# Causal mask of a fused attention block: one mask product for each PSUM bank in place of one for each head

## The chip, the cores and the metric

The kernel runs on one core of one Trainium2 chip. The metric is the device time of one execution in microseconds. Before the change the median of three runs is 605.62 us (605.59 to 606.1).

## The reference

The input x has 4 batches of 1024 tokens with 128 channels. A spectral layer (in effect a fixed 128x128 matrix), an attention layer with 16 heads of 8 channels that share one key and one value head, and the spectral layer again are each added to x, each on a layernorm of it:

```python
x = x + 0.5 * ffn(layernorm(x))
x = x + attn(layernorm(x))
x = x + 0.5 * ffn(layernorm(x))

# attn
latent = x @ Wc_down
q = (latent @ Wq_up).reshape(Bsz, Tlen, 16, 8)
k, v = split(latent @ Wkv_up)                        # 8 channels each
att = einsum('bthd,bsd->bhts', q, k) / sqrt(8)
att = where(tril(ones((Tlen, Tlen))), att, -inf)     # the causal mask
att = softmax(att, axis=-1)
y = einsum('bhts,bsd->bthd', att, v).reshape(Bsz, Tlen, C)
return y @ Wc_proj
```

## The kernel before

**Units and sweeps.** Attention is cut into 16 units (4 batches x 4 groups of 4 heads), and each unit is swept twice. Both sweeps are issued from one program whose order of items is written ahead by a planner (class `Plan`), with estimated costs of its own; each engine walks the same list. The planner's cost table is not touched, so items follow each other as before.

**Sweep 1** finds the largest score of each query. `sweep1` (lines 704 to 729) fills one of three PSUM banks `s1p` with query rows x key columns: a block of 128 queries (`tb`, 0 to 7) against a piece of up to 512 keys (`width`), for as many heads side by side as fit (`heads`, at most 4; at most 2 for the first block). Each head is one product (line 724) that contracts over 72 rows. The last 128 columns of a head whose piece ends on the diagonal need the triangle; a second product (line 727) adds it, `causal16` as weights and `ident16` as moving operand, 128 columns. VectorE then reduces the bank to maxima (line 1037). In a unit the tiles on the diagonal are: widths 128 (2 tiles of 2 heads), 256 (2 of 2), 384 (4 of 1), 512 (4 of 1), and for the second half 128 (1 of 4), 256 (2 of 2), 384 (4 of 1), 512 (4 of 1).

**Sweep 2** makes the scores transposed, 128 keys x up to 512 queries, with the maximum subtracted (75 rows), in one of three banks `st`. `scores` (lines 739 to 754) puts one head into a bank where the width `w` is over 256 and two where it is 256 or 128 (`per`). Keys on the diagonal (`ki >= 4 * c`) get a mask product for each head (line 752: `ident16` as weights, `causal16` moving, 128 columns). In a unit each of the two query halves has four such key blocks, of widths 512, 384, 256 and 128. ScalarE takes the exponent of the whole bank into `probs` (line 868). `values` (line 774) multiplies by the values into `o_ps`, four heads side by side in strips of 32 rows.

**Around them.** The same TensorE also does the transposes and projections of prologue and epilogue (lines 650, 655, 685, 694, 702) and, where the planner expects it to wait, runs of filler products into a free bank (line 760, `warm`, 4 products of 128 columns each). TensorE waits for a free bank on `s1_free` (three tiles back) and on `exp_done`. Each tile of either sweep signals its reader once, at its last product.

Of the kernel before, what the change touches and what calls it, by code (L numbers as in the profile page):

```python
# [10 lines left out]
P = 128  # L11
# [7 lines left out]
ROWS = PARTS * PARTS * HD  # L19
# [87 lines left out]
def max_count(u, part):  # L107

    before = sum(2 if v in HALVED else 1 for v in range(u % SLOTS, u, SLOTS))
    return 16 * (before + (part + 1 if u in HALVED else 1))  # L110
# [15 lines left out]
def start_items():  # L126

    out = [("do", "ln1a", 0), ("do", "ln1b", 0), ("do", "ln1a", 1)]
    out += [("job", "zT", 0), ("post", "zT", 0), ("do", "ln1b", 1), ("fill", 10), ("job", "ffn", 0), ("job", "zT", 1), ("post", "zT", 1)]
    out += [("fill", 6), ("job", "ffn", 1), ("post", "ffn", 0), ("do", "ln2a", 0), ("do", "ln2b", 0)]  # L130
    out += [("fill", 24), ("job", "z2T", 0), ("post", "z2T", 0), ("post", "ffn", 1), ("do", "ln2a", 1)]
    out += [("fill", 8), ("job", "q", 0), ("post", "q", 0), ("job", "kv", 0), ("post", "kv", 0), ("fill", 20)]
    out += [("job", "kT", 0), ("post", "kT", 0), ("do", "ln2b", 1), ("job", "z2T", 1), ("post", "z2T", 1)]
    return out
# [283 lines left out]
def macaron_program(nc, x, w_down, w_q, w_kv, w_proj, w_real, w_imag, bias, consts, out):  # L418
# [6 lines left out]
    start = start_items()  # L425
# [3 lines left out]
    with ctx:  # L429
        def sb(name, shape, dt=f32):  # L430
            return ctx.enter_context(nc.sbuf_tensor(name, shape, dt))
# [11 lines left out]
        ident16 = sb("ident16", [P, P], bf16)  # L443
        ones16 = sb("ones16", [P, P], bf16)
        causal16 = sb("causal16", [P, P], bf16)
# [11 lines left out]
        k_sb = sb("k_sb", [ROWS_ALL, B, T], bf16)  # L457
# [164 lines left out]
        def _(pe):  # L622
            seen = counter()
            mm = nc.tensor.matmul
# [81 lines left out]
            def sweep1(n, u, t):  # L706

                tb, lo, width, h0, heads, diagonal = S1[t]
                b, slot = u // GROUPS, u % SLOTS
                queries, at = q_sb[0:ROWS, slot, tb // TILES, :, :], P * (tb % TILES)  # L710
                if t == 0:
                    if u == 0:
                        pe.wait_ge(q_direct, 16 * PARTS * PARTS)
                    else:
                        pe.wait_ge(q_loaded[slot][0], 16 * (u // SLOTS) + (16 if slot else 0))
                    pe.wait_ge(k_ready, 2 * b + 1)
                if t == N1_HALF:
                    pe.wait_ge(k_ready, 2 * b + 2)
                    pe.wait_ge(q_loaded[slot][1], 16 * (u // SLOTS + 1))
                if n >= 3:  # L720
                    pe.wait_ge(s1_free, n - 2)
                ps = s1p[n % 3]
                for e in range(heads):
                    last = mm(ps[:, e * width:(e + 1) * width], queries[:, h0 + e, at:at + P],  # L724
                              k_sb[0:ROWS, b, lo:lo + width], start=True, stop=not diagonal)
                    if diagonal:
                        last = mm(ps[:, (e + 1) * width - P:(e + 1) * width], causal16[:, :],  # L727
                                  ident16[:, :], start=False, stop=True)
                last.then_inc(s1_ready, 1)

            exps = [0]
# [1 line left out]
            def exp_until(n):  # L733

                if n > exps[0]:
                    pe.wait_ge(exp_done, n)
                    exps[0] = n

            def scores(n):
                s, h0, per = ST[n]  # L740
                _, u, c, ki, w, first = GROUP[s]
                b, slot = u // GROUPS, u % SLOTS
                if ki == 0 and h0 == 0:
                    pe.wait_ge(max_loaded[slot], max_count(u, c))
                exp_until(n - 2)
                ps = st[n % 3]
                for e in range(per):
                    last = mm(ps[:, e * w:(e + 1) * w], k_sb[0:ROWS_MAX, b, P * ki:P * ki + P],  # L748
                              q_sb[0:ROWS_MAX, slot, c, h0 + e, first:BLK],
                              start=True, stop=ki < 4 * c)  # L750
                    if ki >= 4 * c:
                        last = mm(ps[:, e * w:e * w + P], ident16[:, :], causal16[:, :],  # L752
                                  start=False, stop=True)
                last.then_inc(st_ready, 1)

            def warm(n):
# [21 lines left out]
            for item in start + plan:  # L778
                if item[0] == "s1":
                    sweep1(*item[1:])  # L780
                elif item[0] == "st":
                    scores(item[1])
                elif item[0] == "fill":
                    fill(item[1])
                elif item[0] == "warm":
                    warm(item[1])
                elif item[0] == "pv":
                    values(item[1])
                elif item[0] == "job":
                    job(*item[1:])  # L790
# [398 lines left out]
```

## Time and profile before

| | |
|---|---|
| device time, median of three runs | 605.62 us |
| the three runs | 605.59, 605.62, 606.1 us |
| the profiled execution, first to last instruction | 606.1 us (its device time reads the same, as the highest of the three runs does) |
| TensorE busy (PE) | 578.7 us, 95% |
| VectorE busy (DVE) | 477.9 us, 79% |
| ScalarE busy (ACT) | 383.4 us, 63% |
| GpSimd busy (POOL) | 106.7 us, 18% |
| products of TensorE | 5101, of which 1024 are mask products |

How to read it: a product's own duration in the profile (219 ns for 128 columns) covers its way through the array and overlaps the next ones, so the busy time of TensorE is not a count of columns. What a product costs in a dense stretch is the distance from its start to the next start, which the chain of waits shows as the length of its piece.

### The profile page before, as it was taken

How to read it: one execution, taken by the hardware profiler on the slowest of the kernel's cores; microseconds unless marked ns; L12 is line 12 of the kernel's file. 1: busy time of each engine (PE TensorE's matmuls, PEld its weight loads, DVE VectorE, ACT ScalarE, POOL GpSimd, SP SyncE). 2: the span in 40 equal slices, each digit the busy share in tenths (PEclk: the TensorE clock that was granted, in tenths of full speed). 3: DMA queues.
4: the chain of work that ended last, by engine and by line, in shares of the span. 5: the costliest groups of instructions: out<-in, count | busy, mean ns of one | idle time of the engine just before them, and what ended most of it. 6: DMA issues, size and time to landing. Idle time of an engine off the chain costs nothing.

```text
span 606.1 us, 13190 instructions
## 1 busy us (share of the span) xinstructions
PE 578.7 (95%) x5101; PEld 325.6 (54%) x5101; DVE 477.9 (79%) x1186; ACT 383.4 (63%) x834; POOL 106.7 (18%) x383
## 2 busy tenths in 40 slices
PE   7867999999999999999999999999999999999998
PEld 6754664645454555555464645555555545553347
DVE  3747698988899899997989899988788979874113
ACT  2323227685677487785778685867585776767851
POOL 4203031020021242210212314100003030101200
PEclk7769599999999999999999999999999999998999
DMA  6011101000100110011000110111000100000000
GB/s 182 4 60 55 80 18 46 3 21 21 68 23 21 30 40 21 19 49 40 22 21 21 48 38 4 38 49 40 6 38 3 38 3 18 3 2 2 18 1 19
DMA packets 16977, 18.67 MB, mean 31 GB/s; under 512 B 2427, under 2 KB 14555, under 8 KB 16915
## 3 DMA queue, kind: packets, MB, share of 16 engines
q1 hardware_dynamic: 16243, 17.47, 8.7%
q8 instruction: 40, 0.66, 0.4%
q10 hardware_dynamic: 672, 0.36, 0.2%
q14 instruction: 22, 0.18, 0.1%
HBM read 11.90 MB, written 5.24 MB: 28 GB/s over the span
## 4 chain that ended last, share of the span: by engine, by line
PE 84%; ACT 7%; DVE 5%; issue 2%; DMA 1%; POOL 0%; ACTq 0%; SPq 0%; DVEq 0%
PE o_ps L774 22%; PE s1p L724 21%; PE st L748 20%; PE st L752 5%; PE s1p L727 5%; PE misc L655 4%; ACT probs L868 4%; PE st L760 2%; PE misc L650 2%; ACT z L850 2%; DVE mx_pair L1037 1%; PE misc L685 1%; DMA wkv<-in_w_kv 1%; DVE mx L1037 1%; ACTq L826 0%
## 5 line engine op out<-in xcount | busy, mean ns | idle before, releaser
L868 ACT ACTIVATE probs<-st 128x512 f32<-128x512 f32 (+2 forms) x640 | 311.5, 565 | 146.7 <-PE st L752 99.8
L1037 DVE TENSOR_REDUCE mx_pair<-s1p 128x1 f32<-128x512 f32 (+3 forms) x432 | 261.1, 660 | 40.8 <-PE s1p L724 25.2
L724 PE MATMUL s1p<-k_sb,q_sb 72*128 72x512 bf16 (+3 forms) x768 | 226.0, 334 | 4.2 <-issue 3.1
L748 PE MATMUL st<-q_sb,k_sb 75*128 75x512 bf16 (+3 forms) x768 | 221.3, 330 | 4.5 <-ACT probs L868 2.2
L774 PE MATMUL o_ps<-probs,v_sb 128*32 128x512 f32 (+3 forms) x1536 | 145.0, 495 | 0.0
L1037 DVE TENSOR_REDUCE mx<-s1p 128x2 f32<-128x256 f32 (+2 forms) x192 | 104.2, 594 | 22.5 <-PE s1p L727 21.4
L724 PEld LDWEIGHTS s1p<-k_sb,q_sb 72*128 72x128 bf16 x768 | 74.9, 100 | 81.6 <-DVE mx_pair L1037 25.2
L748 PEld LDWEIGHTS st<-q_sb,k_sb 75*128 75x128 bf16 x768 | 74.1, 98 | 73.6 <-ACT probs L868 28.6
L752 PE MATMUL st<-causal,ident 128*128 128x128 bf16 x512 | 102.5, 221 | 0.0
L727 PE MATMUL s1p<-ident,causal 128*128 128x128 bf16 x512 | 101.8, 223 | 0.0
L774 PEld LDWEIGHTS o_ps<-probs,v_sb 128*32 128x32 f32 x1536 | 40.2, 109 | 68.3 <-issue 60.3
L752 PEld LDWEIGHTS st<-causal,ident 128*128 128x128 bf16 x512 | 50.7, 99 | 13.3 <-issue 1.4
L727 PEld LDWEIGHTS s1p<-ident,causal 128*128 128x128 bf16 x512 | 51.2, 100 | 10.1 <-issue 0.7
L850 ACT ACTIVATE z<-x_sb,shift,rstd 128x128 f32<-128x128 f32 x96 | 39.7, 499 | 17.9 <-DVE shift L924 14.1
L935 DVE STREAM_TRANSPOSE o_turned<-o_sb 128x512 f32<-128x512 f32 x32 | 22.5, 702 | 16.0 <-ACT o_sb L877 16.0
L1123 POOL CAST m_parts<-mx 128x32 bf16<-128x32 f32 x14 | 3.0, 211 | 173.2 <-DVE mx L1046 173.2
L760 PE MATMUL st<-ident 128*128 128x128 bf16 x440 | 30.7, 220 | 0.0
L760 PEld LDWEIGHTS st<-ident 128*128 128x128 bf16 x440 | 26.8, 98 | 3.0 <-issue 0.5
L905 DVE BATCH_NORM_STATS2 stats<-x_sb 128x6 f32<-128x128 f32 x96 | 20.6, 276 | 6.6 <-DMA x_sb<-in_x 6.4
L877 ACT COPY o_sb<-o_ps 128x512 f32<-128x512 f32 x32 | 18.9, 592 | 10.3 <-PE o_ps L774 10.0
L1095 POOL TENSOR_SCALAR shift<-mv 128x4 f32<-128x4 f32 x20 | 4.4, 222 | 116.4 <-DVE rstd L913 116.4
L1086 POOL TENSOR_TENSOR x2b<-x_sb,bias_half 128x512 f32<-128x512 f32 x8 | 10.2, 1274 | 81.2 <-DVE dve_dot L899 81.2
(115 smaller groups left out, 366.5 us busy)
## 6 DMA issues: line engine op xcount, KB each, us to landing
q_sb<-q_parts_dram SPq DMA_DIRECT2D x31, 288.0 KB
q_parts_dram<-q_parts SPq DMA_DIRECT2D x24, 128.0 KB
x_sb<-in_x SPq DMA_DIRECT2D x8, 256.0 KB, 4.6
out<-out_sb SPq DMA_DIRECT2D x8, 256.0 KB, 2.3
q_sb<-mT SPq DMA_DIRECT2D x14, 24.0 KB
const<-in_consts SPq DMA_DIRECT2D x1, 320.0 KB, 5.0
q_sb<-q_parts SPq DMA_DIRECT2D x5, 32.0 KB
q_sb<-q_parts ACTq DMA_DIRECT2D x4, 32.0 KB
```

Source lines behind the costliest of these rows:

```text
L655: last = mm(misc_of[at][:, n * width:(n + 1) * width], lhs[:, n * P:(n + 1) * P], rhs, start=True, stop=True)
L724: last = mm(ps[:, e * width:(e + 1) * width], queries[:, h0 + e, at:at + P], k_sb[0:ROWS, b, lo:lo + width], start=True, stop=not diagonal)
L727: last = mm(ps[:, (e + 1) * width - P:(e + 1) * width], causal16[:, :], ident16[:, :], start=False, stop=True)
L748: last = mm(ps[:, e * w:(e + 1) * w], k_sb[0:ROWS_MAX, b, P * ki:P * ki + P], q_sb[0:ROWS_MAX, slot, c, h0 + e, first:BLK], start=True, st ...
L752: last = mm(ps[:, e * w:e * w + P], ident16[:, :], causal16[:, :], start=False, stop=True)
L760: mm(st[n % 3][:, e * P:(e + 1) * P], ident16[:, :], ident16[:, :], start=True, stop=True)
L774: last = mm(o_ps[32 * h:32 * h + 32, first:BLK], v_sb[:, b, ki, :], probs[:, s % PROBS, h, 0:w], start=(ki == 0), stop=(ki == 4 * c + 3))
L850: ins = nc.scalar.activation(dst[:, t, :], x_sb[j][:, t, :], ACT.Identity, bias=shift[n, m][:, t:t + 1], scale=rstd[n, m][:, t:t + 1])
L868: nc.scalar.activation(probs[:, s % PROBS, h0:h0 + per, 0:w], st[n % 3][:, 0:per * w].rearrange("p (e w) -> p e w", e=per), ACT.Exp, scale ...
L905: ins = v.bn_stats(stats[ln][:, t, :], src[:, t, :])
L935: v.transpose(o_turned[c][:, g, :, :].rearrange("p n c -> p (n c)"), o_sb[n % 2][:, :]).then_inc(o_seen, 1)
L1037: v.tensor_reduce(dst, s1p[n % 3][:, 0:heads * width].rearrange("p (e w) -> p e w", e=heads), axis=AX.X, op=ALU.max, negate=True).then_inc ...
```

## The change

The scores of all heads of a bank are written first. Only the first of them carries the start flag (`start=e == 0`). Then, on the diagonal, one mask product covers all heads of the bank: its output is the 128 columns of each head that hold the triangle (strips, `width` or `w` columns apart), and its moving operand is the one 128-column matrix, read once for each head by a step of zero. Weights and moving matrix are the ones of before. Where a bank holds one head the instructions are as before.

```diff
@@ sweep1
                 for e in range(heads):
                     last = mm(ps[:, e * width:(e + 1) * width], queries[:, h0 + e, at:at + P],
-                              k_sb[0:ROWS, b, lo:lo + width], start=True, stop=not diagonal)
-                    if diagonal:
-                        last = mm(ps[:, (e + 1) * width - P:(e + 1) * width], causal16[:, :],
-                                  ident16[:, :], start=False, stop=True)
+                              k_sb[0:ROWS, b, lo:lo + width], start=e == 0, stop=not diagonal)
+                if diagonal:
+                    last = mm(ps[:, 0:heads * width].rearrange("p (e w) -> p e w", e=heads)[:, :, width - P:width],
+                              causal16[:, :], ident16[:, :].unsqueeze(1).broadcast_to([P, heads, P]),
+                              start=False, stop=True)
                 last.then_inc(s1_ready, 1)
@@ scores
                 for e in range(per):
                     last = mm(ps[:, e * w:(e + 1) * w], k_sb[0:ROWS_MAX, b, P * ki:P * ki + P],
                               q_sb[0:ROWS_MAX, slot, c, h0 + e, first:BLK],
-                              start=True, stop=ki < 4 * c)
-                    if ki >= 4 * c:
-                        last = mm(ps[:, e * w:e * w + P], ident16[:, :], causal16[:, :],
-                                  start=False, stop=True)
+                              start=e == 0, stop=ki < 4 * c)
+                if ki >= 4 * c:
+                    last = mm(ps[:, 0:per * w].rearrange("p (e w) -> p e w", e=per)[:, :, 0:P], ident16[:, :],
+                              causal16[:, :].unsqueeze(1).broadcast_to([P, per, P]), start=False, stop=True)
                 last.then_inc(st_ready, 1)
```

TensorE, the four-head tile of sweep 1 late in the program, between sweep-2 work and a projection (`s1p1` is bank 1 of sweep 1). Before:

```order
L748 MATMUL st1<-q_sb,k_sb 128x384
L752 MATMUL st1<-causal16,ident16 128x128
L724 MATMUL s1p1<-k_sb,q_sb 128x128
L727 MATMUL s1p1<-ident16,causal16 128x128
...
L650 MATMUL misc<-const,z3 128x128 x4
```

Between the rows marked by dots the pair of rows ahead of them stands three more times. With the change:

```order
L749 MATMUL st1<-q_sb,k_sb 128x384
L753 MATMUL st1<-causal16,ident16 128x128
L724 MATMUL s1p1<-k_sb,q_sb 128x128 x4
L727 MATMUL s1p1<-ident16,causal16 128x512
L650 MATMUL misc<-const,z3 128x128 x4
```

The four mask products of 128 columns have become one of 512, behind the last head; what stands on either side is as it was.

TensorE, a little later, the two-head tiles of sweep 2 (`st2`, `st0` and `st1` are its banks), widths 256 and 128. Before:

```order
L748 MATMUL st2<-q_sb,k_sb 128x256
L752 MATMUL st2<-causal16,ident16 128x128
...
L748 MATMUL st0<-q_sb,k_sb 128x256
L752 MATMUL st0<-causal16,ident16 128x128
...
L724 MATMUL s1p2<-k_sb,q_sb 128x512
L748 MATMUL st1<-q_sb,k_sb 128x128
L752 MATMUL st1<-causal16,ident16 128x128
...
L724 MATMUL s1p0<-k_sb,q_sb 128x512
```

Where dots stand the pair ahead of them comes once more. With the change:

```order
L749 MATMUL st2<-q_sb,k_sb 128x256 x2
L753 MATMUL st2<-causal16,ident16 128x2x128
L749 MATMUL st0<-q_sb,k_sb 128x256 x2
L753 MATMUL st0<-causal16,ident16 128x2x128
L724 MATMUL s1p2<-k_sb,q_sb 128x512
L749 MATMUL st1<-q_sb,k_sb 128x128 x2
L753 MATMUL st1<-causal16,ident16 128x256
L724 MATMUL s1p0<-k_sb,q_sb 128x512
```

Each bank's two mask products have become one of 256 columns. For heads of 256 columns its output is two strips with a gap between them (2x128); for heads of 128 columns the strips touch (256).

In the whole program the mask products go from 1024 to 752. 512 stay as they are; 224 pairs (96 in sweep 1, 128 in sweep 2) and 16 fours (sweep 1) become one product each. Of these 240 merged products, 128 write strips with a gap between them and 112 write one unbroken stretch. No other engine's instructions change.

## Rows read from the trace of the kernel before

**Rows 1.** The page's busy time by engine, and its granted clock in 40 slices.
```profile
PE 578.7 (95%) x5101; PEld 325.6 (54%) x5101; DVE 477.9 (79%) x1186; ACT 383.4 (63%) x834; POOL 106.7 (18%) x383
PEclk7769599999999999999999999999999999998999
```

**Rows 2.** The chain that ended last, share of the span by engine, and by line.
```profile
PE 84%; ACT 7%; DVE 5%; issue 2%; DMA 1%; POOL 0%; ACTq 0%; SPq 0%; DVEq 0%
PE o_ps L774 22%; PE s1p L724 21%; PE st L748 20%; PE st L752 5%; PE s1p L727 5%; PE misc L655 4%; ACT probs L868 4%; PE st L760 2%; PE misc L650 2%; ACT z L850 2%; DVE mx_pair L1037 1%; PE misc L685 1%; DMA wkv<-in_w_kv 1%; DVE mx L1037 1%; ACTq L826 0%
```

**Rows 3.** Groups by form: count, busy us and mean ns; then idle us before.
```profile
L752 PE MATMUL st<-causal,ident 128*128 128x128 bf16 x512 | 102.5, 221 | 0.0
L727 PE MATMUL s1p<-ident,causal 128*128 128x128 bf16 x512 | 101.8, 223 | 0.0
L748 PE MATMUL st<-q_sb,k_sb 75*128 75x256 bf16 x128 | 28.1, 278 | 0.3
```

**Rows 4.** Chain in order of time, a dense stretch at 302: start us, length us, piece.
```profile
302.02 0.06 PE s1p L727
302.08 0.16 PE st L748
...
304.86 0.06 PE st L748
304.92 0.06 PE st L752
...
305.27 0.06 PE st L752
305.33 0.22 PE s1p L724
```

**Rows 5.** The same view, the last 15 us: filler (L760) and f32 transposes (L650).
```profile
591.55 8.71 PE st L760 x156
600.26 0.44 PE misc L650 x4
```

**Rows 6.** The same view, 55 to 65 us.
```profile
57.22 3.12 issue
60.34 1.44 PE s1p L724 x3
...
63.48 0.11 PE s1p L724
63.59 0.11 PE s1p L727
...
64.34 0.43 PE s1p L724
```

**Rows 7.** By stretch, L727, then L752: us, PE busy (count), PEld, granted clock, DMA.
```profile
0.00:58.40 58.40, 7.43 (x32) 3.73 (x32) 0.80 0.25 75
58.40:72.00 13.60, 2.19 (x8) 1.18 (x8) 0.53 0.19 78
72.00:550.00 478.00, 92.15 (x472) 46.28 (x472) 1.00 0.08 26
...
0.00:58.40 58.40, 1.10 (x5) 0.49 (x5) 0.80 0.25 75
58.40:72.00 13.60, 3.23 (x11) 1.62 (x11) 0.53 0.19 78
72.00:550.00 478.00, 91.88 (x464) 45.46 (x464) 1.00 0.08 26
550.00:606.00 56.00, 6.31 (x32) 3.15 (x32) 0.96 0.04 11
```

**Rows 8.** The chain by line, 72 to 550 us.
```profile
by line: PE o_ps L774 25.1%; PE s1p L724 24.8%; PE st L748 22.4%; PE st L752 5.5%; PE s1p L727 5.3%; PE misc L655 4.2%; ACT probs L868 3.6%; DVE mx_pair L1037 1.8%; ACT z L850 1.4%; PE misc L650 1.4%; issue 1.4%; PE misc L685 0.9%; PE misc 
```

**Rows 9.** Waits of TensorE's weight loads, 72 to 550 us: total us, times, longest us.
```profile
PEld s1p L724 <- DVE mx_pair L1037: 25.1, 76, 0.8
...
PEld st L748 <- ACT probs L868: 14.8, 51, 0.5
...
PEld s1p L724 <- DVE mx L1037: 6.8, 13, 0.8
```

## The prediction

> **What bounds the kernel now.** I read four views, from the coarse to the fine. The page's busy times [rows 1] name TensorE, 95% busy, with VectorE at 79% and ScalarE at 63%. That share overlaps itself, so the chain of waits has to confirm it, and it does [rows 2]: 84% of the chain lies on TensorE, 7% on ScalarE, 5% on VectorE. The two mask lines, L752 and L727, hold about 5% each, so the change works on 10% of a path that does bind. Next come the groups by form [rows 3]: 512 mask products in either sweep, at 221 and 223 ns. Those are latencies. What a product costs in a dense stretch is the length of its piece in the chain, and that is where the sum starts [rows 4].
>
> In the dense stretch the chain goes from 302.02 to 305.33 us in 32 pieces: 15 masks of 128 columns, 5 score products of 512, 4 of 384, 4 of 256 and 4 of 128, together 7552 columns. At the full clock of 2.4 GHz, which the profile grants there [rows 1], the columns alone take 7552 / 2.4 = 3147 ns. The pieces took 3310. The remaining 163 ns are 5.1 ns for each product: a fixed part on top of its columns. The eight products of 128 columns from 304.86 to 305.33 say the same, 58.75 ns each against 53.3 for the columns [rows 4]. The filler, where 156 products follow each other with one matrix on both sides and nobody to wait for, took 8.71 us [rows 5], 55.8 ns each, a fixed part of 2.5 ns.
>
> **What the change removes.** No column. A merged mask product streams 128 columns for each of its heads, as the separate ones did. What goes is 1024 - 752 = 272 products with their weight loads. The weight loads lie beside the products: in the stretch of [rows 4] every product changes its weights, and still a 128-column product comes each 58.75 ns. So a removed product gives back its fixed part and nothing else.
>
> Worked out for a pair of heads at full clock: before, four products (head, mask, head, mask) with 4 x 5.1 = 20.4 ns of fixed parts; after, three. With 5.1 for each of the three the pair gives back 5.1 ns. There is one new neighbourhood, though, a head's product directly behind another into the same bank, with no mask and no signal between. The trace has no such place among the scores. The filler is the nearest row [rows 5], at 2.5 ns. With it the pair costs 2.5 + 5.1 + 5.1 = 12.7 and gives back 7.7 ns. For sweep 2 I take 7.7, since there the two heads share their weights (the same 128 keys), as the filler's products do. For sweep 1, where each head brings its own weights, I take 5.1.
>
> - Sweep 2: 128 pairs x 7.7 = 0.99 us (5.1 each: 0.65).
> - Sweep 1: 96 pairs x 5.1 = 0.49 us (7.7 each: 0.74).
> - Sweep 1, 16 fours: three products fewer, 15.3 ns each = 0.24 us (with 2.5 between heads 40.8 - 17.7 = 23.1: 0.37).
> - Sum 1.72 us, ends 1.39 and 2.10.
>
> **What of it lies on the path.** Three discounts. Up to 58.4 us the first units wait for the loads and the way of the queries through DRAM: 37 masks lie there [rows 7], ahead of a 3.12 us wait that no product sets [rows 6]. They count nothing. From 58.4 to 72 us TensorE runs at 1.2 GHz. It had stood idle for that wait. Eight products of 128 columns there took 63.48 to 64.34 us, 107 ns each [rows 6], and 128 / 1.2 = 106.7, so there is no fixed part to save. The 19 masks of that stretch [rows 7] count nothing either. From 72 to 550 us there are 936 masks [rows 7]; the chain holds 5.5% + 5.3% of 478 us = 51.6 us of mask pieces [rows 8], and 936 x 58.75 ns is 55.0, so 94% of them are on the chain. In the remaining ones TensorE waits for a bank: 46.7 us of such waits of its weight loads, in 140 places of at most 0.8 us [rows 9], and what is saved just ahead of one is waited off. The last 32 masks I take as the middle ones. So (936 + 32) x 0.94 / 1024 = 0.89 of the sum counts: 1.72 x 0.89 = **1.5 us**, with ends 1.2 and 1.9.
>
> The edits that cost nothing: the start flag on the first head alone adds and removes no instruction. The signal to VectorE or ScalarE still sits on the bank's last product; it comes 5 to 23 ns sooner, and nothing new waits. SP's and GpSimd's queues are untouched. Late next, where TensorE gets faster, is ScalarE's exponent, 3.6% of the middle chain [rows 8] and idle for a third of the time [rows 1]: it takes a few of the nanoseconds, and that is in the 0.89.
>
> **The unknown: a stepped pattern.** No product in the trace reads its moving operand with a step of zero between runs, or writes two strips with a gap. Nothing excludes that it starts its second run late, nor that it starts it without loss. The lower bound of the cost is nil, since the run inside is 128 neighbours, as in every product here. The upper bound comes from the row of products that stream slower than bf16: the f32 transposes, 0.44 us for four of 128 columns [rows 5], 110 ns each, 54 more than the filler's. If all 512 strips of the 240 merged products went at that pace, the cost would be 512 x 0.89 x 54 = 24.6 us. I take nil: in nature the strips are nearest to the 128-column masks that they replace.
>
> The Trainium skill, Advanced Engine Details and Errata (Memory Cachelines), speaks against this change: it says that any non-contiguous access pattern in PSUM slows matmuls significantly, and that each two consecutive elements should be neighbours for the best throughput. The second half is kept here; the first, taken at its word, would hit the merged products with a gap. No row of this trace shows either.
>
> The Trainium skill, TensorE: Matmul & The Clock Gate (Back-to-back issue gap), gives a warm product N / 2.4 + 2.5 ns. The filler agrees to the tenth [rows 5], the scores and masks do not, at 5.1 [rows 4]. The measurement decides; by the page's figure the estimate would be 272 x 0.89 x 2.5 = 0.6 us.
>
> **The rivals.** The measurement of this kernel can tell 0.2%, 1.2 us, from no change.
>
> - **A, the fixed part stays.** The 2.6 ns between the filler's 2.5 and the scores' 5.1 could belong to the tile (its wait, its signal, the change of bank), not to the product. Then removing products returns 2.5 ns each: 272 x 0.89 x 2.5 = 0.6 us, 605.0. For it: every score product in the trace has a wait or a signal within two products. Against it: inside a pair the head-to-mask pieces have neither, and the eight in a row show no short ones [rows 4]. The Trainium skill's figure above (TensorE: Matmul & The Clock Gate) would come out as this case. That the change doesn't do what it says, because the array takes each strip as a product of its own, gives 605.6 by the same route. So does a saving that the 140 bank waits take whole [rows 9].
> - **B, slower: the stepped patterns stall.** Place: the second and later run of each merged product, above all in the 128 with a gap. Price: at the f32 pace for those 128 alone 256 x 0.89 x 54 = 12.3 us, 605.6 - 1.5 + 12.3 = 616.4; for all 240, 628.7. It decides from (1.5 + 1.2) / (240 x 0.89) = 12.6 ns for each merged product. For it: no row shows such a pattern. Against it: the pattern breaks once in 128 columns. The rule on PSUM's cachelines in the Trainium skill, quoted above (Advanced Engine Details and Errata), would make this case.
> - **C, the clock.** TensorE's granted clock falls where it has stood idle [rows 6]; after the 3.12 us wait it cost 13.6 us at half clock. The change leaves that wait alone, but a stretch at the lower level may begin or end elsewhere, in either direction, by some 1 to 2 us (605.6 to 606 if longer, 602.5 to 603 if shorter). The three runs, 0.5 us apart, show little of it.
>
> **How the numbers follow.** The forecast, 1.2 to 1.9 us gained: 0.53. A in its forms (604.5 to 605.7): 0.33. B: 0.07, most of it at small prices. C: 0.04 longer, 0.03 shorter. The sum is made against the profiled execution, 606.1 - 1.5 = 604.6; the median of the runs stands 0.5 us under it, so the predicted median is 605.6 - 1.5 = 604.1. The range for 8 in 10 goes from 603.2 to 606.1. It takes in the upper end of the gain with some clock, all of A and the mild side of C, and leaves out B's larger prices. Where the forecast holds, its own range is 603.7 to 604.4. Faster by over 0.2% is the forecast from 1.2 us up and C's shorter side: 0.53. Slower: nearly all of B and little of C: 0.08. Within: 0.39.
>
> **What would show it.** In the profile after: 4829 products on TensorE, 368 masks in sweep 1 and 384 in sweep 2. The merged masks of 256 columns last about 278 ns, like a score product of 256 [rows 3], gap or no gap; over 330 would be rival B. In the dense stretch a merged pair's piece is 0.11 us, that of a four 0.22. A head directly behind a head of 128 columns would show 55.8 ns if the filler is the right neighbour in sweep 2, 58.75 if not. The chain's two mask lines fall by little, from 5% and 5%, as the columns stay. The stretch at 1.2 GHz from 58.4 to 72 us stands where it stood; if it moved, the comparison holds that too. The prediction is wrong if the time rises, or if the fixed part of the remaining products grows as their number falls.

## The result and the profile after

The changed kernel takes 601.16 us (median of 7 runs, 600.25 to 605.23) against 605.59 us (7 runs, 604.57 to 606.1): ratio 0.995, 95% interval 0.9926 to 0.9974. A second set on another occasion gives 601.32 (12 runs) against 606.58 (29): 0.992, 0.9894 to 0.9946. The forecast was 604.1, with a range down to 603.2. The direction held and the size did not: 4.4 us in place of 1.5. (The later runs list span and device time together, 1.8 us apart. By that the profiled execution of before, 606.1 us of span, had a device time near 607.9, and the equal 606.1 among the three device times named ahead of the prediction is another execution's; this is worked out, not recorded.)

The page of the changed kernel, busy time by engine, granted clock in 40 slices, and the chain by engine and line, to set beside [rows 1, 2]:

```profile
span 598.5 us, 12646 instructions
PE 570.8 (95%) x4829; PEld 311.2 (52%) x4829; DVE 477.7 (80%) x1186; ACT 382.7 (64%) x834; POOL 105.7 (18%) x383
PEclk8879899999999999999999999999999999998999
PE 83%; ACT 7%; DVE 5%; issue 2%; DMA 1%; POOL 0%; ACTq 0%; SPq 0%; DVEq 0%
PE o_ps L775 22%; PE s1p L724 21%; PE st L749 20%; PE st L753 5%; PE s1p L727 4%; ACT probs L869 4%; PE misc L655 4%; PE st L761 2%; DVE mx_pair L1038 2%; ACT z L851 2%; PE misc L650 2%; PE misc L685 1%; DMA wkv<-in_w_kv 1%; DVE mx L1038 1%; ACTq L827 0%
```

The 272 products are gone (5101 to 4829), TensorE is as much the bound as before, and the first slices of the clock row read 8 8 7 9 8 9 where they read 7 7 6 9 5 9. The clock row, not the busy times, is where most of the gain of this pair of executions lies.

The masks by form, beside a score product of 256 columns (changed kernel: count, busy us, mean ns, idle before):

```profile
L753 PE MATMUL st<-causal,ident 128*128 128x128 bf16 x256 | 56.5, 221 | 0.0
L753 PE MATMUL st<-causal,ident 128*128 128x256 bf16 x128 | 34.6, 273 | 0.0
L749 PE MATMUL st<-q_sb,k_sb 75*128 75x256 bf16 x128 | 24.3, 273 | 0.3
L727 PE MATMUL s1p<-ident,causal 128*128 128x512 bf16 x16 | 6.3, 397 | 0.0
```

A merged mask of 256 columns lasts 273 ns in the mean, as a plain product of 256 columns does, though half of the 128 in the second row write two strips with a gap and all read with a step of zero. From its start to the next product's start it is 112 ns in the median, with the gap or without. The stepped pattern costs nothing. The Trainium skill's rule on non-contiguous patterns (Advanced Engine Details and Errata, Memory Cachelines) does not show for a pattern that breaks once in 128 elements.

The chain of the changed kernel, a dense stretch, for the place of the pieces (start us, length us), beside [rows 4]:

```profile
301.21 0.33 PE s1p L724 x4
301.54 0.22 PE s1p L727
...
303.96 0.22 PE s1p L724 x2
304.18 0.11 PE s1p L727
304.29 0.17 PE st L749
```

A pair's mask takes 0.11 us there and a four's 0.22, as expected. The forecast also named the head directly behind a head: where it has 128 columns it takes 55 ns to the next start in the median (77 such places in sweep 1, 56 in sweep 2), where every head of 128 columns in before takes 58. The starts are recorded in whole ns.

Now the clock. Busy time by stretch of the two kernels, behind the wait that stands in [rows 6] (stretch, length, busy and count of PE, PEld, DVE, ACT, POOL, granted clock, DMA share, GB/s). Before:

```profile
48.00:59.20 11.20, 8.42 (x90) 5.39 (x87) 8.83 (x27) 3.58 (x9) 4.87 (x19) 1.00 0.14 45
59.40:72.80 13.40, 12.46 (x60) 8.43 (x60) 7.44 (x12) 4.26 (x9) 0.00 (x0) 0.50 0.19 79
73.00:80.00 7.00, 7.00 (x90) 4.24 (x91) 6.82 (x23) 0.59 (x1) 2.52 (x13) 1.00 0.17 67
```

Changed:

```profile
48.00:57.20 9.20, 6.89 (x69) 4.06 (x66) 7.35 (x20) 3.10 (x8) 3.89 (x15) 1.00 0.13 44
57.40:64.00 6.60, 5.52 (x22) 3.10 (x23) 3.97 (x7) 2.29 (x5) 0.00 (x0) 0.50 0.19 78
64.20:72.00 7.80, 7.74 (x82) 4.64 (x80) 7.02 (x22) 2.75 (x6) 0.42 (x2) 1.00 0.20 81
```

In both TensorE stands idle near 57 us and its clock then falls from 2.4 to 1.2 GHz (1.00 to 0.50). Before it stays there for 13.7 us, in the changed kernel for 6.8. The wait itself, in the chain of the changed kernel, is little shorter (3.12 us in [rows 6]):

```profile
55.64 0.06 PE st L753
55.70 2.77 issue
58.48 1.44 PE s1p L724 x3
```

To part the span, I follow two marks that both programs have: the first value product (line 774 of before) and a late one, the start of the same group of value products in both. The order of time in the two profiles (start us, busy us, engine, line), before and then changed:

```profile
72.91 0.64 PE L774 MATMUL o_ps<-probs,v_sb 128*32 128x512 f32 x4
...
538.24 0.64 PE L774 MATMUL o_ps<-probs,v_sb 128*32 128x512 f32 x4
```

```profile
67.68 0.64 PE L775 MATMUL o_ps<-probs,v_sb 128*32 128x512 f32 x4
...
531.11 0.64 PE L775 MATMUL o_ps<-probs,v_sb 128*32 128x512 f32 x4
```

| stretch | before | changed | gained |
|---|---|---|---|
| start to the end of the wait | 60.34 | 58.48 | 1.9 us |
| end of the wait to the first value product | 12.57 | 9.20 | 3.4 us |
| first to the late value product | 465.33 | 463.43 | 1.9 us |
| the rest | 67.9 | 67.4 | 0.5 us |
| span | 606.1 | 598.5 | 7.6 us |

The third row is the forecast's mechanism: over 465 us that are free of low-clock stretches in both profiles it gives 1.9 us, as the upper end had it. The second row is the shorter stretch at 1.2 GHz: 6.8 us less of it, at half speed, is 3.4 us. The first goes with the clock of the loading phase: ahead of the wait before had 23.9 us at half clock and the changed kernel 13.7. The profiled pair stands further apart (7.6) than the medians (4.4), since low-clock stretches vary from run to run. How much of them is the change's doing was the question for the runs.

### The profile page after: what moved, and what is told of

Its sections match the earlier page's. It is cut to its first block, busy times and chain, and to the rows that moved or that the text cites. A ratio compares the mean times of both kernels' runs of the same rounds, so it can differ in the third digit from the quotient of the medians.

```text
span 598.5 us, 12646 instructions
## 1 busy us (share of the span) xinstructions
PE 570.8 (95%) x4829; PEld 311.2 (52%) x4829; DVE 477.7 (80%) x1186; ACT 382.7 (64%) x834; POOL 105.7 (18%) x383
## 4 chain that ended last, share of the span: by engine, by line
PE 83%; ACT 7%; DVE 5%; issue 2%; DMA 1%; POOL 0%; ACTq 0%; SPq 0%; DVEq 0%
PE o_ps L775 22%; PE s1p L724 21%; PE st L749 20%; PE st L753 5%; PE s1p L727 4%; ACT probs L869 4%; PE misc L655 4%; PE st L761 2%; DVE mx_pair L1038 2%; ACT z L851 2%; PE misc L650 2%; PE misc L685 1%; DMA wkv<-in_w_kv 1%; DVE mx L1038 1%; ACTq L827 0%
## 5 line engine op out<-in xcount | busy, mean ns | idle before, releaser
L724 PE MATMUL s1p<-k_sb,q_sb 72*128 72x512 bf16 (+3 forms) x768 | 216.9, 331 | 4.0 <-issue 2.8
L749 PE MATMUL st<-q_sb,k_sb 75*128 75x512 bf16 (+3 forms) x768 | 214.0, 328 | 4.2 <-ACT probs L869 1.9
L724 PEld LDWEIGHTS s1p<-k_sb,q_sb 72*128 72x128 bf16 x768 | 70.1, 100 | 85.1 <-DVE mx_pair L1038 27.3
L749 PEld LDWEIGHTS st<-q_sb,k_sb 75*128 75x128 bf16 x768 | 71.3, 98 | 80.0 <-ACT probs L869 30.1
L753 PE MATMUL st<-causal,ident 128*128 128x128 bf16 (+1 forms) x384 | 91.1, 238 | 0.0
L727 PE MATMUL s1p<-ident,causal 128*128 128x128 bf16 (+2 forms) x368 | 89.1, 243 | 0.0
L753 PEld LDWEIGHTS st<-causal,ident 128*128 128x128 bf16 x384 | 37.5, 98 | 9.1 <-issue 0.8
L727 PEld LDWEIGHTS s1p<-ident,causal 128*128 128x128 bf16 x368 | 36.3, 99 | 7.9
L1087 POOL TENSOR_TENSOR x2b<-x_sb,bias_half 128x512 f32<-128x512 f32 x8 | 10.2, 1273 | 80.4 <-DVE dve_dot L900 80.4
```

The costliest lines, as they stand in the source:

```text
L727: last = mm(ps[:, 0:heads * width].rearrange("p (e w) -> p e w", e=heads)[:, :, width - P:width], causal16[:, :], ident16[:, :].unsqueeze( ...
L753: last = mm(ps[:, 0:per * w].rearrange("p (e w) -> p e w", e=per)[:, :, 0:P], ident16[:, :], causal16[:, :].unsqueeze(1).broadcast_to([P, ...
```

## The experiments

Two theories stood at the outset: 1, the products give 2 us and the clock behind the wait the rest; 2, the merged products give it all. In what follows "time at half clock" of a run is (1 - mean granted clock) x 2 x span; for the profiled execution of before it is (1 - 0.966) x 2 x 606.1 = 41 us.

**before_again: the kernel before, once more.**

> The kernel before, unchanged, for its spread and its clock in every run. Theory 1 (the change saves some 2 us in TensorE's products and the rest of the 4.4 us is how long TensorE stays at 1.2 GHz after its wait near 57 us): spans and granted clocks vary together here too, and runs at a clock of 0.98 would be near 601 us of span. Theory 2 (the merged products alone gain 4 to 5 us): the times stay within 604.5 to 606.1 us of device time and the clock doesn't matter.

606.31 us (12 runs, 602.32 to 608.14); ratio 1.0009, 0.9987 to 1.003. Its runs and all runs of before that were made beside the experiments, 111 in all, have a mean span of 604.2 +- 0.2 us and 33.1 +- 0.5 us at half clock (the spread given is that of the mean). The one run at a clock of 0.983 has a span of 600.5, the twelve runs' other spans 603.7 to 606.3. Time and clock go together, as theory 1 has it, and a kernel's span moves by 7 us with nothing changed (600.5 to 607.9 us). Over the 111 runs a us more at half clock goes with 0.26 +- 0.02 us more span. That it is not 0.5 may lie in the loading phase, which holds a part of that time: there 10.2 us less of it went with 1.9 us in the profiled pair.

**before_warm and after_warm: filler in the wait.** Ahead of the wait for the second half of unit 0's queries, TensorE multiplies into the sweep-1 bank that is free. The two waits of before are moved behind the filler:

```diff
+                if n >= 3:
+                    pe.wait_ge(s1_free, n - 2)
+                ps = s1p[n % 3]
                 if t == N1_HALF:
+                    if u == 0:
+                        for e in range(44):
+                            mm(ps[:, (e % 4) * P:(e % 4 + 1) * P], ident16[:, :], ident16[:, :],
+                               start=True, stop=True)
                     pe.wait_ge(k_ready, 2 * b + 2)
                     pe.wait_ge(q_loaded[slot][1], 16 * (u // SLOTS + 1))
```

> The kernel before, with 44 filler products of 128 columns placed into the free sweep-1 bank in the wait near 57 us, where TensorE stands idle for 3.1 us. Theory 1: the clock no longer falls to 1.2 GHz after the wait; the stretch of 13.6 us at half clock shrinks or goes, and the time falls by 4 to 6 us to about 600 us. Theory 2: the time stays at 605 us, since that stretch was no bound. Output as in the reference, only filler is added.

> The changed kernel with the same 44 filler products. Theory 1: it is 2.0 us (1.5 to 2.5) faster than before_warm, about 598 us, and spreads less than the changed kernel did (600.3 to 605.2). Theory 2: it stays 4 to 5 us faster than before_warm.

before_warm: 600.37 us, ratio 0.9923 (0.9901 to 0.9945). after_warm: 597.71 us, 0.9871 (0.984 to 0.9903). The stretch at half clock is gone, and the first value product comes at 67.40 us in place of 72.91 (before_warm, by stretch as above, and its first and late value product in order of time):

```profile
0.00:56.00 56.00, 42.82 (x371) 35.24 (x372) 33.58 (x143) 13.63 (x33) 16.84 (x44) 0.79 0.25 76
56.00:72.00 16.00, 15.20 (x167) 10.00 (x165) 12.24 (x30) 8.06 (x18) 0.62 (x3) 1.00 0.20 79
```

```profile
67.40 0.64 PE L778 MATMUL o_ps<-probs,v_sb 128*32 128x512 f32 x4
...
532.85 0.64 PE L778 MATMUL o_ps<-probs,v_sb 128*32 128x512 f32 x4
```

after_warm:

```profile
66.29 0.64 PE L779 MATMUL o_ps<-probs,v_sb 128*32 128x512 f32 x4
...
529.64 0.64 PE L779 MATMUL o_ps<-probs,v_sb 128*32 128x512 f32 x4
```

Between the marks before_warm takes 465.45 us, as before did (465.33), and after_warm 463.35: 2.1 us for the merging. The medians stand 2.7 us apart, the mean spans 2.6 +- 0.6. Theory 2 is out: with the clock held up at that place the change is worth some 2 to 2.7 us, not 4 to 5. With 597.7 us, 1.3% under the kernel before, after_warm is also the fastest kernel of the study.

The chain of before_warm, where the profile of before has only "issue", names what the wait is for, the queries' way back from DRAM:

```profile
52.87 0.77 SPq L581
53.63 0.04 issue
53.67 6.43 DMA q_sb<-q_parts_dram
```

**order_warm: the order without the merging** (on top of before_warm; sweep 2 alike):

```diff
                 for e in range(heads):
                     last = mm(ps[:, e * width:(e + 1) * width], queries[:, h0 + e, at:at + P],
-                              k_sb[0:ROWS, b, lo:lo + width], start=True, stop=not diagonal)
-                    if diagonal:
+                              k_sb[0:ROWS, b, lo:lo + width], start=e == 0, stop=not diagonal)
+                if diagonal:
+                    for e in range(heads):
                         last = mm(ps[:, (e + 1) * width - P:(e + 1) * width], causal16[:, :],
-                                  ident16[:, :], start=False, stop=True)
+                                  ident16[:, :], start=False, stop=e == heads - 1)
```

> As before_warm, but the mask products of a bank stand behind all of its heads, still one for each head, with the start flag on the first head alone: the change's order and flags without its merging. Theory 1: as before_warm within 0.5 us, since the number of products is the same; if the order alone gives 3 ns for each head ahead of a mask, up to 1 us faster. Rival: the gain is in the order, then it is 1.5 to 2 us faster than before_warm.

600.69 us (8 runs), as before_warm; but the marks resolve more than the medians:

```profile
67.34 0.64 PE L780 MATMUL o_ps<-probs,v_sb 128*32 128x512 f32 x4
...
531.56 0.64 PE L780 MATMUL o_ps<-probs,v_sb 128*32 128x512 f32 x4
```

464.22 us against 465.45: the order alone gives 1.23 of the 2.10 us, without one product less, somewhat over what theory 1 allowed it. What it takes away are turns between products of 72 or 75 rows and of 128: two in a pair, six in a four, 224 x 2 + 16 x 6 = 544, of which 0.89 count, so 2.5 ns for a turn. Two other things change at such a turn in the merged tiles, the start flag and whether the bank was just written. The kept traces part them. From a product's start to the next start, median in ns, between the two marks, where the next is a bf16 product too:

| product | behind one with other rows | behind one with the same rows |
|---|---|---|
| before, score of 512 columns, sweep 1 | 218 (225) | 215 (37) |
| before, score of 512 columns, sweep 2 | 218 (232) | 215 (52) |
| order_warm, mask of 128 columns, sweep 1 | 59 (319) | 55 (124) |
| order_warm, mask of 128 columns, sweep 2 | 58 (311) | 55 (92) |

The number of places stands in brackets. The scores of 512 columns all carry the start flag and all go to a bank of their own. The masks never carry it, and each stands behind a product into its own bank. In both it is the row count of the product ahead, be it 72 against 75, that parts 5 ns from 2. The two upper rows were there in the trace of the kernel before.

**split_warm: twice the mask products** (on top of before_warm; sweep 2 alike):

```diff
-                        last = mm(ps[:, (e + 1) * width - P:(e + 1) * width], causal16[:, :],
-                                  ident16[:, :], start=False, stop=True)
+                        for half in range(2):
+                            last = mm(ps[:, (e + 1) * width - P + 64 * half:(e + 1) * width - P + 64 * half + 64],
+                                      causal16[:, :], ident16[:, 64 * half:64 * half + 64],
+                                      start=False, stop=half == 1)
```

> As before_warm, with each mask product cut in two of 64 columns: 1024 products and weight loads more, no column more. Theory 1 (a product costs 2.5 ns over its columns where it has the same number of rows as the one ahead, 5 where not; weight loads are hidden): 2.3 us slower than before_warm over the stretch from the first to the last value product, and 4.6 at most. Rival (a weight load of 128 columns needs some 55 ns by itself and is hidden only under as many columns): each half takes 55 ns and the kernel is 25 us or more slower.

```profile
66.09 0.64 PE L781 MATMUL o_ps<-probs,v_sb 128*32 128x512 f32 x4
...
533.86 0.64 PE L781 MATMUL o_ps<-probs,v_sb 128*32 128x512 f32 x4
```

467.77 us, 2.3 slower than before_warm, as theory 1 said: some 910 more products and weight loads at 2.5 ns. In the median a first half, behind its head, takes 32 ns to the next start, and a second half, behind the first, 28; the columns alone take 26.7. The rival, weight loads that 64 columns can't hide, would have cost ten times as much. A product with no turn costs its columns and 2.5 ns. That is the figure of the Trainium skill for a warm product (TensorE: Matmul & The Clock Gate, Back-to-back issue gap), and with the filler of [rows 5] and these marks the trace agrees.

**sweep1_warm and sweep2_warm: the sweeps apart.**

> As before_warm, with sweep 1 merged alone. With 5.1 ns for a product whose number of rows differs from the one ahead and 2.5 where it does not, a pair gives back 7.7 ns and a four 23.1: 0.74 + 0.37 us, times 0.9 = 1.0 us between the first and the last value product. By the forecast's sizes (5.1 and 15.3): 0.65 us.

> As before_warm, with sweep 2 merged alone: 128 pairs at 7.7 ns, times 0.9 = 0.9 us between the first and the last value product; at 5.1 ns 0.6 us. The two sweeps together should make the 2.1 us of after_warm against before_warm.

sweep2_warm gives 1.13 us between the marks (66.40 to 530.72 us). sweep1_warm fell to half clock for 6.8 us near 317 us, so its late mark says nothing. Up to value product 640 sweep 1 gave 0.48 us, sweep 2 0.53 and both together (after_warm) 0.94. They add up within the 0.1 us that the marks resolve, and sweep 1 is worth about 1 us (2.10 - 1.13 = 0.97), not the 0.65 of the forecast's sizes.

**after_again, early_only, late_only: whose is the clock?** early_only merges where `u < 2`, late_only where `u >= 2`, else the code of before.

> The changed kernel again, for its spread. Theory 1a (the merged products early in the program also shorten the time that TensorE stays at 1.2 GHz after its wait near 57 us): granted clock mostly 0.974 to 0.983, where the kernel before had mostly 0.965 to 0.977, and a median some 4 us under before. Theory 1b (the merging gives 2 us, and the rest of the 4.4 us was the draw of seven runs): the clocks are those of before, and the median lies 2 us under before.

> Mask products merged for units 0 and 1 alone, one eighth of them, all that run before about 90 us. Theory 1a: most of the 2.4 us that lie beyond the products' own saving come with it: 2 to 3 us faster than before. Theory 1b: 0 to 0.3 us, same as before.

> Mask products merged for units 2 to 15 alone. Theory 1a: 1.8 to 2.0 us faster than before, with before's clocks. Theory 1b: the same 1.8 to 2.0 us, and no slower than the changed kernel.

| kernel | runs | median us | ratio (95%) | mean span us | us at half clock |
|---|---|---|---|---|---|
| before, all its runs | 111 | 605.9 | | 604.2 +- 0.2 | 33.1 +- 0.5 |
| changed (both sets) | 19 | 601.2 | 0.992 (0.9894 to 0.9946), second set | 600.3 +- 0.4 | 29.4 +- 1.5 |
| early_only | 12 | 604.96 | 0.9962 (0.9935 to 0.9989) | 603.0 +- 0.5 | 29.6 +- 1.2 |
| late_only | 12 | 603.16 | 0.9952 (0.9922 to 0.9981) | 601.7 +- 0.7 | 33.1 +- 2.0 |

Half of the 30 merged products of units 0 and 1 stand ahead of 72 us, where [rows 7] says that products don't bind. The last stands at 140 us, later than was expected; by their fixed parts the later half gives back under 0.2 us. And yet early_only is 0.4% faster than the runs of before made beside it, and 1.2 us faster in the mean span than all 111. It comes with the changed kernel's time at half clock, 3.5 us under that of all runs of before (the changed kernel's is 3.7 under), which is 2 to 3 times the error of either difference; late_only comes with that of before. Theory 1a fits. 1b, 2 us in all, lies outside the interval of the second set, which begins at 3.3 us, though not outside that of the first, which begins at 1.6.

Of the 3.9 us between the mean spans of before and changed some 2.0 are the products', by the marks. The 3.7 us less at half clock are worth 1.9 us if they all lie where TensorE binds (0.5 each) and 0.9 by the slope over the 111 runs. So 0.9 to 1.9 us are the clock's, and up to 1 us of the mean is put down to neither.

**order_early, split_early, early_sweep1, early_sweep2: what in the early merging.** As early_only, but with the order alone, with the halves of split_warm, or with one sweep merged.

> As the kernel before, but in units 0 and 1 the masks of a bank stand behind its heads, one for each head still. If the early merging shortens the time at 1.2 GHz by having fewer, longer products, this changes nothing: time at half clock (from each run's mean granted clock and span) near 33.5 us as before, and no change of the time. If it is the order (fewer turns between products of 72 or 75 rows and of 128), it goes to about 29.5 us at half clock as with early_only, and the time falls by 1.5 to 2 us.

> As the kernel before, but in units 0 and 1 each mask product is cut in two of 64 columns. If fewer and longer products are what shortens the time at 1.2 GHz, more and shorter ones lengthen it or leave it: 33.5 us or more at half clock, time as before or up to 2 us slower. If it is only that the early program's length or timing differs from before (any change would do), it falls below 31 us here too.

> Masks merged in units 0 and 1, in sweep 1 alone. Profiles so far show the stretch at 1.2 GHz behind the wait near 57 us 13.7 us long in all five programs whose early masks are not merged, and 6.8, 10.2 and 10.2 us in the three where they are. If the sweep-1 merges (the one four and the pairs at 62 to 70 us among them) do it, the stretch is 10.2 us or less here and the time at half clock near 29.5 us; if not, 13.7 and 33.

> The same in sweep 2 alone. If the sweep-2 merges do it, 10.2 us or less and 29.5 us at half clock; if not, 13.7 and 33. If either sweep is enough or both are needed, the two kernels say so together.

> order_early once more, for the place of its half clock: its sum over 12 runs, 30.2 us, stood between before and early_only. If the order of the masks is enough to shorten the stretch behind the wait, it is 10.2 us or less here; if the merging is needed, 13.7.

> early_only once more, for the same: 10.2 us or less if early merging shortens the stretch, 13.7 if the three short ones so far were chance.

| kernel | ratio (95%) | us at half clock | stretch behind the wait in its profile |
|---|---|---|---|
| order_early | 0.998 (0.9956 to 1.0004) | 30.2 +- 1.5 | 13.7 us, and 13.7 in order_early_b |
| split_early | 1.0013 (0.9988 to 1.0037) | 32.9 +- 1.0 | 13.7 |
| early_sweep1 | 0.9986 (0.9964 to 1.0009) | 33.3 +- 1.4 | 13.7 |
| early_sweep2 | 0.9999 (0.9977 to 1.0021) | 31.5 +- 0.8 | 10.2 |
| early_only | 0.9962 (0.9935 to 0.9989) | 29.6 +- 1.2 | 10.2, and 10.2 in early_only_b |

The times of the first four can't be told from before's. I looked at the stretch in their profiles instead. In early_sweep2 the clock is back before 71 us, in early_sweep1 it is not (granted clock in the last column but two; early_sweep2, then early_sweep1):

```profile
66.00:69.00 3.00, 3.00 (x18) 2.48 (x17) 1.88 (x4) 1.32 (x3) 0.00 (x0) 0.50 0.19 78
69.00:71.00 2.00, 2.00 (x17) 1.26 (x19) 0.80 (x2) 0.00 (x0) 0.00 (x0) 0.78 0.19 80
```

```profile
66.00:69.00 3.00, 3.00 (x20) 2.36 (x19) 2.08 (x3) 1.54 (x4) 0.00 (x0) 0.50 0.19 78
69.00:71.00 2.00, 2.00 (x10) 1.75 (x10) 0.69 (x1) 0.00 (x0) 0.00 (x0) 0.50 0.19 80
```

Of the programs without filler, all five profiles with the early sweep-2 masks merged (changed 6.8 us, after_again, early_only, early_only_b and early_sweep2 10.2) have the stretch shorter, and all seven without (before, before_again, late_only, order_early twice, split_early, early_sweep1) have it at 13.7 us. The grouping was made when eight of the twelve were known.

There is a rival that these runs do not rule out: where in the wait the clock falls. Granted clock of one us of before, of early_sweep2 and of the changed kernel:

```profile
59.00:60.00 1.00, 0.00 (x0) 0.00 (x0) 0.00 (x0) 0.64 (x2) 0.00 (x0) 0.63 0.18 74
59.00:60.00 1.00, 0.97 (x4) 0.47 (x5) 0.56 (x1) 0.00 (x0) 0.00 (x0) 0.82 0.19 74
57.00:58.00 1.00, 0.00 (x0) 0.00 (x0) 0.00 (x0) 1.00 (x3) 0.00 (x0) 0.65 0.18 74
```

By these shares the clock fell at 59.3 us in before, 1.1 us ahead of the end of its wait (60.34); at 59.6 in early_sweep2, 0.6 us behind the end (59.03); at 57.3 in the changed kernel, 1.2 us ahead (58.48). Up to its first merged mask, at 64.4 us, early_sweep2 is the program of before, so this place moves with nothing changed. In the seven profiles with 13.7 us the fall lies between 2.18 us ahead of the end and 0.24 behind it, in the four with 10.2 us 0.33 to 0.61 behind. That parts these eleven as well as the merging does. Only the changed kernel's own profile, with 6.8 us where before and order_early (1.4 us ahead) had 13.7, speaks for the work alone. Nor do the times confirm it: the four reach the first value product 11.4 to 11.5 us behind the end of the wait in place of 12.1 to 12.6, about 1 us sooner, and the 12 runs of early_sweep2 are no faster (0.9999, with room for 1.4 us).

So that the early merges in sweep 2 shorten the stretch is a lead and not shown. The order alone left it at 13.7 us in two profiles, though its 30.2 us at half clock leave even that open over twelve runs. What sets the length of the stretch stays open.

## Why the prediction missed

- **What binds and what is removed.** Right: TensorE before and after, no column fewer, 272 products fewer, weight loads hidden, chain shares hardly moved.
- **The sum, 1.5 us with ends of 1.2 and 1.9.** It came to 1.9 us between the marks in the profiled pair and 2.1 with filler: the upper end or just over it. The mis-sized term is sweep 1, taken at 5.1 ns for a pair and 15.3 for a four because each head brings its own weights. The runs give about 1.0 us for it; at 7.7 and 23.1 it would have been (0.74 + 0.37) x 0.89 = 1.0. New weights cost nothing there; the turns between heads and masks do. For sweep 2 the 7.7 ns was right by luck: the reason given, that its two heads share their weights, is not what saves.
- **The fixed part.** The 5.1 ns read from [rows 4] was two things: 2.5 for a product (split_warm) and 2.5 for a turn between row counts (order_warm). In before every product of that stretch's diagonal tiles sits at a turn, so the row could not part them. Other rows could: "the trace has no such place" holds for heads in one bank, but before has 89 scores of 512 columns behind a score with the same rows, 215 ns against 218, and in the 37 of sweep 1 the weights change. Rival A took the extra 2.6 ns to belong to the tile and not to the product. It was right that it is not the product's, and wrong that it stays: the merging removes turns as well.
- **Rival B, the stepped pattern.** Nil, as taken: 273 ns for strips as for a plain product.
- **Rival C, the clock. Here the forecast failed.** It said that the change leaves the wait alone and a stretch at the lower level may move either way, and gave a shorter one 3 in 100. The wait did stay (2.77 us for 3.12), but the stretch behind it did not (6.8 us for 13.7), nor did the clock of the loading phase. Together they are over 5 of the 7.6 us in the profiled pair, where the forecast had at most 1 to 2 for a shorter stretch. Of the 4.4 us between the medians about 2 go when filler holds the clock up in the wait. I set the 19 masks from 58.4 to 72 us to nothing because at 1.2 GHz a product has no fixed part to save. As a price of products that was right, as a price of those 14 us it took their length as given. Whether the changed work shortens them, or where the clock happened to fall, stays open.
- **The range.** It was sized on three runs 0.5 us apart; 111 runs of the same kernel have spans from 600.5 to 607.9 us. That spread is of single runs: the medians of before's sets stay between 605.6 and 606.6 us, so it was the clock's part of the gain, not the noise of a median, that left the range.

## What to carry to other kernels

Where a bound engine's clock falls after a wait, price that stretch by itself: here 44 filler products in the wait took away 13.7 us at half clock, brought the first value product 5.5 us forward and the median from 605.55 to 600.37 us, more than the change under study earned with 272 products fewer. Put products with the same number of rows next to each other: of the 2.1 us the order alone gave 1.2, with not one product less. And compare two programs by marks that both have, in stretches of equal clock: the marks agree to 0.1 us between programs that differ only in the filler (465.33 and 465.45, 463.43 and 463.35), where medians of a dozen runs leave 1 to 2.

## What the runs showed of the hardware

- At 2.4 GHz a product of 64 or 128 columns costs its columns and 2.5 ns, with a weight load of its own each time; behind a product with another number of rows (72, 75 or 128) it costs 2.5 ns more, with the start flag or without, in the same bank or another (215 against 218 ns at 512 columns, 55 against 58 at 128).
- A moving operand read with a step of zero and an output in two strips ran at the full rate: 273 ns for 2 x 128 columns, as for 256 in one piece, and 112 ns to the next start.
- After much the same wait (2.8 to 3.8 us of idle time) TensorE's granted clock stayed at its lower level for 6.8, 10.2 or 13.7 us; what decides it was not found. 44 filler products in that wait kept the clock up.
- The clock can also fall far from such a wait: for 6.8 us at 192 us in before_again and at 317 us in sweep1_warm, where TensorE was busy for 5.98 of the 7 us ahead.
